# A graph-attention layer with residual and layer norm on one core: the residual moved from GpSimd to VectorE, and the instruction lists and the first batch reordered

**Profile.** The page is one execution under the profiler, slowest core; times in us unless marked ns, Lnnn a source line. Parts: engine busy times, 40 slices in busy tenths (PEclk is TensorE's granted clock), DMA queues, the critical chain, the costliest instruction groups (busy, mean ns, idle before and its releaser), DMA issues.

```text
span 1932.6 us, 25176 instructions
## 1 busy us (share of the span) xinstructions
PE 1876.6 (97%) x8210; PEld 1542.6 (80%) x8210; DVE 1402.7 (73%) x1745; ACT 1081.9 (56%) x1327; POOL 496.2 (26%) x715
## 2 busy tenths in 40 slices
PE   7899999999999999999999999999999999999994
PEld 6788888888888888888888888888888888888883
DVE  4667777677776787776777777777767767768775
ACT  4556655556555566555565555655555665556653
POOL 0123322133322233221233212332212332213323
PEclk9999999999999999999999999999999999999997
DMA  7666556755566655557555666655676655665532
GB/s 242 167 185 169 153 160 160 202 172 168 133 171 185 185 168 153 162 160 203 172 172 132 170 179 185 171 159 152 166 198 180 173 135 160 178 193 174 170 78 98
DMA packets 407913, 323.34 MB, mean 167 GB/s; under 512 B 340176, under 2 KB 340176, under 8 KB 407760
## 3 DMA queue, kind: packets, MB, share of 16 engines
q1 hardware_dynamic: 407888, 323.03, 60.2%
HBM read 173.02 MB, written 67.11 MB: 124 GB/s over the span
## 4 chain that ended last, share of the span: by engine, by line
DVE 24%; DMA 18%; issue 15%; ACT 13%; POOL 12%; PE 11%; SPq 5%; DVEq 1%; ACTq 0%; POOLq 0%
DMA turning<-turning 18%; PE pairs L427 8%; DVE p_sb L745 6%; DVE stats L754 5%; POOL x_sb L347 4%; DVE xT_lo L661 4%; POOL rstd L354 3%; SPq L252 3%; ACT p_sb L566 3%; ACT p_sb L568 3%; PE pairs L447 3%; ACT wh_hi L555 3%; POOL var_eps L352 3%; DVE wh_lo L676 2%; DVE x_joined L670 2%
## 5 line engine op out<-in xcount | busy, mean ns | idle before, releaser
L427 PE MATMUL pairs<-w_hi,xT_hi 128*128 128x512 f32 x2048 | 802.9, 392 | 26.7 <-DVE xT_lo L661 20.6
L427 PE MATMUL pairs<-w_lo,xT_hi 128*128 128x512 f32 x2048 | 798.9, 390 | 0.0
L427 PE MATMUL pairs<-w_hi,xT_lo 128*128 128x512 f32 x2048 | 798.6, 390 | 0.0
L347 POOL TENSOR_TENSOR x_sb<-p_sb,x_sb 128x1024 f32<-128x1024 f32 x128 | 308.0, 2406 | 1048.8 <-DVE p_sb L745 1048.8
L427 PEld LDWEIGHTS pairs<-w_hi,xT_hi 128*128 128x128 f32 x2048 | 385.7, 188 | 118.9 <-DVE xT_lo L661 36.4
L427 PEld LDWEIGHTS pairs<-w_hi,xT_lo 128*128 128x128 f32 x2048 | 385.7, 188 | 80.7
L427 PEld LDWEIGHTS pairs<-w_lo,xT_hi 128*128 128x128 f32 x2048 | 385.9, 188 | 79.4
L527 ACT ACTIVATE turning<-x_stage 128x2048 uint16<-128x2048 uint16 x126 | 240.2, 1906 | 363.2 <-DMA turning<-turning 363.2
L447 PE MATMUL pairs<-wh_hi,adjT 128*128 128x512 f32 x1024 | 399.6, 390 | 3.7 <-DVE prod L683 3.5
L447 PE MATMUL pairs<-wh_lo,adjT 128*128 128x512 f32 x1024 | 399.1, 390 | 0.0
L676 DVE TENSOR_TENSOR wh_lo<-pairs,wh_hi 128x1024 fp32r<-128x1024 f32 x128 | 156.1, 1219 | 227.3 <-ACT wh_hi L555 227.3
(11 more groups left out here) (54 smaller groups left out, 983.8 us busy)
## 6 DMA issues: line engine op xcount, KB each, us to landing
x_stage<-in_x SPq DMA_DIRECT2D x128, 512.0 KB, 3.7
x_sb<-in_x SPq DMA_DIRECT2D x128, 512.0 KB, 6.0
out<-x_sb SPq DMA_DIRECT2D x128, 512.0 KB, 2.7
adj_int<-in_adj SPq DMA_DIRECT2D x128, 256.0 KB, 3.3
v_sb<-in_W SPq DMA_DIRECT2D x8, 256.0 KB, 6.7
x_sb<-in_W SPq DMA_DIRECT2D x8, 256.0 KB, 7.3
adjT_b<-adj_b SPq DMA_TRANSPOSE x128, 3.6
turning<-turning SPq DMA_TRANSPOSE x126, 5.0
```

Source lines behind the costliest of these rows:

```text
L347: pool.tensor_tensor(x_sb[:, t, :], p_sb[:, t % 2, :], x_sb[:, t, :], ALU.add).then_inc(res_done, 1)
L427: mm = pe.matmul(bank, xs[:, t % 2, k, :], ws[:, k, cols(c)], start=(k == 0 and i == 0), stop=(k == K - 1 and i == 2))
```

**Timings so far.**

| | before |
|---|---|
| median of 3 runs | 1933.51 us (1930.76 to 1935.28) |
| the profiled execution, and its span | 1934.65 us, 1932.6 us |
| PE busy | 1876.6 us (97%), 8210 matmuls |
| DVE busy | 1402.7 us (73%) |
| ACT busy | 1081.9 us (56%) |
| POOL busy | 496.2 us (26%) |
| mean granted clock of PE | 0.993 |

**Reference program.**

```python
Wh = matmul(h, W).reshape(B, N, H, F).transpose(0, 2, 1, 3)
Wh1 = matmul(Wh, a[:, :, :F, :]); Wh2 = matmul(Wh, a[:, :, F:, :])
e = leaky_relu(Wh1 + Wh2, negative_slope=0.2)          # one score per row and head
att = softmax(where(adj == 0, NEG_INF, e), axis=-1) * adj
h_prime = matmul(att, Wh)                               # heads joined again
x = layernorm(x + elu(h_prime), axis=-1)
```

**Modification.** The residual x + p leaves POOL's list and stands in DVE's list, behind each elu. The lists of SP, ACT and DVE are reordered within a batch. In the first batch x's second tile is loaded ahead of W and transposed by PE ahead of all products, and tiles 0 and 1 are computed by halves of W (half 0 of both tiles, then half 1 of both). What is computed stays the same.

```diff
--- before.py
+++ after.py
@@ -274,24 +274,24 @@
                     store_y(b - 1, 1)
                 if after > 0:
                     turn_x(b + 1, 1)
+                load_next_x(b, 0, before)
+                load_next_x(b, 1, before)
+                if after > 1:
+                    load_next_stage(b + 2, 0, 4 * b + 5)
+                if after > 0:
+                    turn_x(b + 1, 2)
                 if before > 0:
                     store_y(b - 1, 2)
                     store_y(b - 1, 3)
-                load_next_x(b, 0, before)
-                load_next_x(b, 1, before)
                 load_next_x(b, 2, before)
                 load_next_x(b, 3, before)
-                if after > 1:
-                    load_next_stage(b + 2, 0, 4 * b + 5)
-                if after > 0:
-                    turn_x(b + 1, 2)
 
             load_stage(0, 0)
+            load_stage(0, 1)
             for c in range(C):
                 for k in range(K):
                     sp.dma_start(w_stage(k, c), w_rows[k][:, cols(c)]).then_inc(w_in[c][k], 16)
                 if c == 0:
-                    load_stage(0, 1)
                     load_adj(0, 0)
                     load_adj(0, 1)
             sp.dma_start(p_sb[:, :, :].rearrange("p s d -> p (s d)"),
@@ -341,11 +341,6 @@
                                base=0, pattern=[[-1, P]], channel_multiplier=1).then_inc(consts, 1)
             pool.wait_ge(consts, 6)
 
-            def residual(b, t):
-                pool.wait_ge(elu_done, 4 * b + t + 1)
-                pool.wait_ge(x_in[t], 16 * (b + 1))
-                pool.tensor_tensor(x_sb[:, t, :], p_sb[:, t % 2, :], x_sb[:, t, :], ALU.add).then_inc(res_done, 1)
-
             def norm_factors(b, t):
                 n = 4 * b + t
                 pool.wait_ge(mean_var_done, n + 1)
@@ -375,26 +370,15 @@
                 if before > 0:
                     count_excess(b - 1, 1 - s, before - 1)
                     for t in range(T):
-                        residual(b - 1, t)
-                    for t in range(T):
                         norm_factors(b - 1, t)
 
             whole_loop(pool, batch)
             count_excess(B - 1, 1, 2)
-            residual(B - 1, 0)
-            residual(B - 1, 1)
-            norm_factors(B - 1, 0)
-            residual(B - 1, 2)
-            norm_factors(B - 1, 1)
-            residual(B - 1, 3)
-            norm_factors(B - 1, 2)
-            norm_factors(B - 1, 3)
+            for t in range(T):
+                norm_factors(B - 1, t)
...
@@ -409,6 +393,25 @@
                                       x_stage[:, t, k * P:(k + 1) * P], ident[:, :])
                 mm.then_inc(xT_turned, 1)
 
+            def wh_half(t, c, w_arrives):
+                for k in range(K):
+                    if w_arrives:
+                        pe.wait_ge(w_lo_done, K * c + k + 1)
+                    for i, (xs, ws) in enumerate(((xT_hi, w_hi), (xT_hi, w_lo), (xT_lo, w_hi))):
+                        mm = pe.matmul(pairs[:, WH_PAIR[t], cols(c)], xs[:, t % 2, k, :], ws[:, k, cols(c)],
+                                       start=(k == 0 and i == 0), stop=(k == K - 1 and i == 2))
+                return mm
+
+            def first_wh_tiles():
+
+                for c in range(C):
+                    for t in range(2):
+                        if c == 0:
+                            pe.wait_ge(xT_lo_done, t + 1)
+                        mm = wh_half(t, c, t == 0)
+                        if c == C - 1:
+                            mm.then_inc(wh_summed, 1)
+
             def wh_tile(b, t, before):
                 n = 4 * b + t
 
@@ -419,15 +422,7 @@
                     else:
                         pe.wait_ge(v_done, n - T + 1)
                 for c in range(C):
-                    bank = pairs[:, WH_PAIR[t], cols(c)]
-                    for k in range(K):
-                        if before == 0 and t == 0:
-                            pe.wait_ge(w_lo_done, K * c + k + 1)
-                        for i, (xs, ws) in enumerate(((xT_hi, w_hi), (xT_hi, w_lo), (xT_lo, w_hi))):
-                            mm = pe.matmul(bank, xs[:, t % 2, k, :], ws[:, k, cols(c)],
-                                           start=(k == 0 and i == 0), stop=(k == K - 1 and i == 2))
-                    if before == 0 and t == 0 and c == 0:
-                        turn_x(1)
+                    mm = wh_half(t, c, False)
                 mm.then_inc(wh_summed, 1)
 
             def agg_tile(b, t):
@@ -449,15 +444,19 @@
                 mm.then_inc(agg_summed, 1)
 
             def batch(b, s, before, after):
-                wh_tile(b, 0, before)
-                if before > 0:
+                if before > 0:
+                    wh_tile(b, 0, before)
                     for t in range(T):
                         agg_tile(b - 1, t)
-                for t in range(1, T):
-                    wh_tile(b, t, before)
+                    wh_tile(b, 1, before)
+                else:
+                    first_wh_tiles()
+                wh_tile(b, 2, before)
+                wh_tile(b, 3, before)
 
             pe.wait_ge(consts, 6)
             turn_x(0)
+            turn_x(1)
             whole_loop(pe, batch)
             for t in range(T):
                 agg_tile(B - 1, t)
@@ -577,14 +576,12 @@
                 if before > 0:
                     split_wh(p, 3, before - 1, WH_PAIR[3])
                     split_x(b, 1, False)
-                part_planes(b, 3, before)
                 read_adj(b, s, 0, before)
                 read_adj(b, s, 1, before)
                 if before > 0:
                     raise_powers(p)
+                part_planes(b, 3, before)
                 split_x(b, 2, False)
-                if after > 0:
-                    part_planes(b + 1, 0, 1)
                 if before > 0:
                     exp_v(p, 0, before - 1)
                     exp_v(p, 1, before - 1)
@@ -592,26 +589,29 @@
                 split_wh(b, 0, before, WH_PAIR[0])
                 if before > 0:
                     exp_v(p, 3, before - 1)
+                if after > 0:
+                    part_planes(b + 1, 0, 1)
                 keep_adj(b, s, 0, before)
                 read_adj(b, s, 2, before)
                 keep_adj(b, s, 1, before)
                 read_adj(b, s, 3, before)
-                if after > 0:
-                    part_planes(b + 1, 1, 1)
+                split_x(b, 3, False)
+                split_wh(b, 1, before, WH_PAIR[1])
                 if before > 0:
                     norm(p, 0)
                     norm(p, 1)
-                split_wh(b, 1, before, WH_PAIR[1])
-                split_x(b, 3, False)
+                if after > 0:
+                    part_planes(b + 1, 1, 1)
                 keep_adj(b, s, 2, before)
+                if after > 0:
+                    split_x(b + 1, 0, False)
+                split_wh(b, 2, before, WH_PAIR[2])
+                if after > 0:
+                    part_planes(b + 1, 2, 1)
                 if before > 0:
                     norm(p, 2)
                     norm(p, 3)
                 keep_adj(b, s, 3, before)
-                split_wh(b, 2, before, WH_PAIR[2])
-                if after > 0:
-                    split_x(b + 1, 0, False)
-                    part_planes(b + 1, 2, 1)
 
             split_x(0, 0, True)
             for c in range(C):
@@ -745,6 +745,11 @@
                 dve.scalar_tensor_tensor(out=p_sb[:, t % 2, :], in0=p_sb[:, t % 2, :], scalar=-1.0,
                                          in1=v_sb[:, t, :], op0=ALU.add, op1=ALU.max).then_inc(elu_done, 1)
 
+            def residual(b, t):
+                dve.wait_ge(elu_done, 4 * b + t + 1)
+                dve.wait_ge(x_in[t], 16 * (b + 1))
+                dve.tensor_tensor(x_sb[:, t, :], p_sb[:, t % 2, :], x_sb[:, t, :], ALU.add).then_inc(res_done, 1)
+
             def row_stats(b, t, before):
                 n = 4 * b + t
                 dve.wait_ge(res_done, n + 1)
@@ -770,47 +775,55 @@
                     weigh(p, 3, before - 1, WH_PAIR[3])
                     split_x(b, 1, False)
                     score(p, 3)
+                    coefs(p, 1 - s, before - 1)
                 join(b, 2)
-                if before > 0:
-                    coefs(p, 1 - s, before - 1)
                 split_x(b, 2, False)
-                join(b, 3)
                 if before > 0:
                     scale(p, 0, before - 1, AGG_PAIR[0])
                     scale(p, 1, before - 1, AGG_PAIR[1])
                     elu(p, 0)
+                if before > 0:
+                    residual(p, 0)
+                join(b, 3)
+                if before > 0:
                     scale(p, 2, before - 1, AGG_PAIR[2])
                     elu(p, 1)
+                    residual(p, 1)
                     scale(p, 3, before - 1, AGG_PAIR[3])
                     elu(p, 2)
+                    residual(p, 2)
+                    row_stats(p, 0, before - 1)
```

(92 more changed lines are left out.)

**Predicted.** The prediction took PE to bound the kernel and summed steady batches, first batch and end as 1933.5 - 13.5 - 9 - 0.5 = 1910.5 us. It predicted 1910 us, with a range of 1903 to 1923 us.

**Outcome.** New time over old: 0.9828, so faster.

The changed kernel takes 1901.2 us (median of 4 runs, 1900.47 to 1902.14), beside 1934.39 us before in the same comparison: ratio 0.9828, 95% interval 0.9807 to 0.9849.

What follows compares the result with a forecast made beforehand.

Steps and rivals of the forecast that it cites:

- The step that PE bounds the kernel, so that only its idle time can be won: Whole kernel: PE is busy for 97% of the span, so only its idle time and the slow clock behind it can be won.
- The step that 26 waits of 0.6 us make 15.7 us, of which 12 to 15 us are won in the steady batches: Steady batches: PE's 26 waits for `xT_lo` without the longest make 15.7 us; the new lists should win 12 to 15 us.
- the 13.5 us in the sum: Steady batches: the gain entered in the forecast's sum, from an expected 12 to 15 us.
- The step that these waits go because tile 3's split is put ahead of two norms: Steady batches: tile 3's split goes ahead of two norms and Wh's tile-1 split on ACT, winning 12 to 15 us.
- The step that the first batch wins 9 us, from a wait for W's second half, its slow clock and a wait for tile 3: First batch: 3 + 4.9 us of waits and about 2 us of slow clock, less 1 us because W lands later.
- The step that DVE takes on 2.2 us a batch and can carry it: DVE: four residuals less faster elu add about 2.2 us per batch of some 60 us, bearable at 73% busy.
- The strongest counter-case: DVE's list: waits for ACT's exponentials delay tile 3's split 1 us a batch, PE waits 32 us longer, about 1956 us; slower 0.07.
- The step that the end of the run wins 0.5 us: End of the run: stays almost equal, -0.5 us.

**Why the prediction was wrong in size and right in direction.**

**The main cause.** The forecast was 1910 us, and 1901.2 us were measured. Before, PE did not set the pace of the steady batches. A loop through the transposing DMAs, ACT, DVE and POOL, closed from one batch to the next without a matmul, took about 58.9 us where PE's 256 matmuls take 58.0 us. The new lists break it: ACT takes the norms of tiles 2 and 3 behind the planes of the next batch, and SP the stores behind them. That move alone, in ACT's and SP's lists, brought the kernel before from 1934.5 to 1911.5 us and PE to 6619 matmuls in 1500 us, exactly as many as the whole change. The first batch gives the other 8 to 10 us. The new lists without this move were not run, so whether their other moves would have been enough is open; two of them, tile 3's split and the first scales, were not.

**The step that PE bounds the kernel, so that only its idle time can be won.** This was the step that failed first. What was won did lie in late starts of PE, but their size was set by the loop and not by the step that PE waited for. The busy share of 97% suggested the step; the chain of waits on the same page gave PE 11%. With the loop cut, PE has 96% of the chain at almost the same busy share. The Trainium skill, page "Perfetto Trace Analysis", section "Identifying the Most-Contended Engine", says that matmul busy time is a poor measure of how close a kernel is to roofline, because pipelined matmuls look smaller in the trace. This case agrees that the share says little, with 97% before and 98% after a gain of 33 us; the reason given is not shown here.

**The step that 26 waits of 0.6 us make 15.7 us, of which 12 to 15 us are won in the steady batches.** This is the mis-sized term: the steady batches gave 25.1 us, 11.6 us more than the 13.5 us in the sum. The table of waits counts from the modelled end of the last matmul. Matmuls last 0.39 us but start 0.227 us apart, so a late start costs 0.16 us more than the wait shown, the one behind it about 0.1 us, and delays shorter than 0.16 us don't appear at all. From start to start tile 3 had cost 24.3 us. The Trainium skill, page "TensorE: Matmul & The Clock Gate", section "Step-by-step: what each phase is for", explains the spacing: the drain of one matmul overlaps the fill of the next. Starts 0.227 us apart fit that; as the ends are modelled, they don't prove it.

**The step that these waits go because tile 3's split is put ahead of two norms.** The place where PE waited was named rightly, the cause was not. With that split alone moved, the kernel took 1924.0 us: tile 3 was on time, and PE lost 20.8 us waiting for the first scale, in the fourth aggregation tile. With the first scales moved too it took 1925.4 us, and PE lost 21.5 us at the next batch's tile 0. Each move passed most of the delay on, since the loop stayed nearly as long: a batch took 58.6 us in both, 58.9 us before.

**The step that the first batch wins 9 us, from a wait for W's second half, its slow clock and a wait for tile 3.** Right in size, 8.1 us, and near in its parts: from start to start the first 48 matmuls had lost 7.9 us and now lose 1.8 us, tile 3's had lost 6.8 us and now lose 2.5 us, and a wait for tile 2 that was not foreseen takes 2.0 us back. But the new order of the first batch won little of it by itself. The early load and transpose of x's second tile and the halves of W, alone, gave 1933.9 us against 1934.7 us: PE came to tile 2 earlier and waited 4.3 us for it, then 5.0 us for tile 3. Moving tile 3's split alone took away all of the 6.8 us at tile 3, and the second batch's first product started at 61.0 us instead of 67.5 us; in the changed kernel it started at 59.5 us. These are single traces, and those of kernels with the old order and the old place of the split lie up to 1.3 us apart there (67.5 to 68.8 us), so most of the 8.1 us comes with the split's place and only some 1.5 us more with the new order.

**The step that DVE takes on 2.2 us a batch and can carry it.** The price was right, 2.3 us; that DVE is 73% busy was no reason. In the old lists that work lay on the loop and cost 2.2 us a batch: with the residual moved alone the kernel took 2003.9 us. The strongest counter-case, in which waits for ACT's exponentials delay tile 3 by 1 us a batch and the time is 1956 us, thus came true in the old lists, at twice its price and by DVE's own work: elu waited 36 us in all for the exponentials with the residual on either engine. The new lists averted it. In them the residual could as well stay on POOL, at 1902.2 us.

**The step that the end of the run wins 0.5 us.** It won 0.3 us.

**What to carry to other kernels.**

When one engine is 97% busy and the chain that ended last still names mostly others, look for a loop among the others that returns to the same instruction one iteration later; its length, not the engine's waits, is the iteration time. Moving the step that the engine waited for only moved the wait here, twice: cut the loop, at a step that nothing urgent needs and that stands ahead of urgent ones in an in-order list. And size the gain by starts in an equal stretch of time, not by the table of waits.

**What the hardware showed beyond that.**

Elu reads two tiles of SBUF, and in the kernel before it took 1.22 us with POOL quiet and up to 2.96 us beside POOL's residual, which reads two as well: an elu begun at 976.34 us ended at 978.93 us, 1.1 us after POOL's residual of 975.45 to 977.84 us, and the longest, begun at 1915.10 us, ended at 1918.06 us, 1.1 us after the residual of 1914.64 to 1916.98 us. The Trainium skill, page "SBUF — State Buffer", section "SBUF: two separate sides", describes a port pair that such DVE and GpSimd operations hold one at a time, the other blocked; the one end behind the other fits that, and the mean of elu fell to 1.22 us when the residual left POOL.

At the start of the changed kernel, the load of x's tile 2 was issued at 12.06 us and landed at 23.3 us, behind W and the broadcast of a in the same queue, so tile 2's transpose got under way at 25.74 us, no sooner than before (25.59 us).
